# The queue that loads x and stores the result: ScalarE's instead of the sync engine's

**Profiler page.** The page is one execution under the profiler, slowest core; times in us unless marked ns, Lnnn a source line. Parts: engine busy times, 40 slices in busy tenths (PEclk is TensorE's granted clock), DMA queues, the critical chain, the costliest instruction groups (busy, mean ns, idle before and its releaser), DMA issues.

```text
span 746.1 us, 18717 instructions
## 1 busy us (share of the span) xinstructions
PE 675.9 (91%) x6332; PEld 361.5 (48%) x6332; DVE 627.5 (84%) x930; ACT 428.8 (57%) x581; POOL 579.5 (78%) x665
## 2 busy tenths in 40 slices
PE   5899766889998999999999999999999999999886
PEld 4789523444444444444444444444444444455432
DVE  2688658999887999998999899988898899989852
ACT  3453445676555666666565666566666666644520
POOL 3146567699887989989998999899999998966543
PEclk9999988999999999999999999999999999999998
DMA  8463399999999999999999999999999999999972
GB/s 273 181 167 116 83 160 170 190 205 201 214 203 219 222 221 217 225 212 220 220 221 205 215 219 220 210 221 219 219 225 217 216 215 200 195 201 175 184 148 84
DMA packets 427908, 147.91 MB, mean 198 GB/s; under 512 B 413792, under 2 KB 415456, under 8 KB 427744
## 3 DMA queue, kind: packets, MB, share of 16 engines
q1 hardware_dynamic: 427872, 147.44, 96.6%
HBM read 26.28 MB, written 16.78 MB: 58 GB/s over the span
## 4 chain that ended last, share of the span: by engine, by line
SPq 22%; PE 22%; DVE 18%; DMA 15%; issue 12%; POOL 8%; ACT 3%; DVEq 1%; POOLq 0%; ACTq 0%
DMA rows<-in_x_dram 6%; PE ps_ffn L1080 6%; SPq L355 6%; PE ps_proj L1069 5%; PE ps_q L1044 5%; DMA n2T<-n_parts 5%; SPq L341 4%; SPq L348 4%; DVE o_parts L675 4%; SPq L306 4%; DVE most L808 3%; SPq L312 3%; POOL n_parts L383 2%; DMA raw<-in_L_xattn_Wv_dram 1%; DVE rows L792 1%
## 5 line engine op out<-in xcount | busy, mean ns | idle before, releaser
L1080 PE MATMUL ps_ffn<-ffn,n2T 128*128 128x512 f16 x768 | 178.4, 382 | 23.8 <-DMA n2T<-n_parts 21.4
L383 POOL TENSOR_TENSOR n_parts<-n,n_parts 128x512 f16<-128x512 f32 x128 | 155.2, 1229 | 42.5 <-ACT n_parts L477 42.5
L1069 PE MATMUL ps_proj<-WoT,oT 128*128 128x512 f16 x768 | 177.9, 382 | 8.6 <-DMA oT<-o_parts 8.6
L1044 PE MATMUL ps_q<-WqT,n1T 128*128 128x512 f16 x768 | 181.6, 387 | 2.3 <-DVE q_sum L802 2.1
L578 ACT ACTIVATE prob<-shifted,factors 128x1024 f32<-128x1024 f32 x64 | 73.5, 1149 | 191.3 <-DVE shifted L814 191.3
L1080 PEld LDWEIGHTS ps_ffn<-ffn,n2T 128*128 128x128 f16 x768 | 71.2, 98 | 129.4 <-DMA n2T<-n_parts 38.9
L433 POOL TENSOR_TENSOR rows<-rows,bias_rows 128x512 f32 (+1 forms) x64 | 113.3, 1770 | 0.0
L1069 PEld LDWEIGHTS ps_proj<-WoT,oT 128*128 128x128 f16 x768 | 71.0, 98 | 86.8 <-DMA oT<-o_parts 8.0
L1044 PEld LDWEIGHTS ps_q<-WqT,n1T 128*128 128x128 f16 x768 | 71.1, 99 | 85.4 <-issue 9.6
L842 DVE SCALAR_TENSOR_TENSOR prob_parts<-prob,prob_parts 128x1024 f16<-128x1024 f32 x64 | 92.1, 1440 | 4.2 <-ACT prob_parts L584 4.2
L477 ACT ACTIVATE n_parts<-n 128x512 f16<-128x512 f32 x128 | 79.7, 622 | 8.1 <-DMA n1T<-n_parts 5.4
(11 more groups left out here) (136 smaller groups left out, 835.1 us busy)
## 6 DMA issues: line engine op xcount, KB each, us to landing
rows<-in_x_dram SPq DMA_DIRECT2D x32, 512.0 KB, 4.1
out_dram<-rows SPq DMA_DIRECT2D x32, 512.0 KB, 3.4
key_stack<-ffn SPq DMA_DIRECT2D x12, 128.0 KB, 2.8
raw<-in_ctx_dram SPq DMA_DIRECT2D x1, 1024.0 KB, 6.0
raw<-in_L_xattn_Wk_dram SPq DMA_DIRECT2D x4, 256.0 KB, 7.6
raw<-in_L_xattn_Wv_dram SPq DMA_DIRECT2D x1, 1024.0 KB, 10.4
wide<-cos_sin_dram SPq DMA_DIRECT2D x1, 1024.0 KB, 12.4
raw<-n_L_ffn_w_freq_real_dram SPq DMA_DIRECT2D x2, 512.0 KB, 9.2
```

The lines of the kernel that those rows point to most:

```text
L383: return pool.tensor_tensor(to, whole, high, ALU.subtract)
L1044: last = pe.matmul(ps_q[:], n1T[:, t % 2, left, c], WqT[:, right, :, c, :], start=(c == 0 and i == 0), stop=(c == C - 1 and i == 2))
L1069: last = pe.matmul(ps_proj[:], oT[:, t % 2, left, c], WoT[:, right, :, c, :], start=(c == 0 and i == 0), stop=(c == C - 1 and i == 2))
L1080: last = pe.matmul(ps_ffn[:], n2T[:, t % 2, left, c], ffn[:, right, c], start=(c == 0 and i == 0), stop=(c == C - 1 and i == 2))
```

**Starting point.**

| | before |
|---|---|
| time, median of 3 runs | 745.59 us (742.12 to 746.33) |
| the profiled execution: its time, its span | 747.91 us, 746.1 us |
| TensorE matmul busy (PE) | 675.9 us, 91% |
| VectorE (DVE) | 627.5 us, 84% |
| GpSimd (POOL) | 579.5 us, 78% |
| ScalarE (ACT) | 428.8 us, 57% |
| the one hardware queue of all DMAs | 96.6% of 16 engines' span |
| chain that ended last | SPq 22%, PE 22%, DVE 18%, DMA 15%, issue 12%, POOL 8%, ACT 3% |

**Task.**

```python
def layernorm(x): return (x - mean(x)) / sqrt(var(x) + 1e-5)        # over the last axis

q = layernorm(x) @ Wq.T + bq                     # (8, 1024, 512)
k, v = ctx @ Wk.T + bk, ctx @ Wv.T + bv          # (8, 64, 512)
probs = softmax(q_h @ k_h.T / sqrt(32))          # for each of 16 heads
x = x + concat(probs @ v_h) @ Wo.T + bo
z = layernorm(x)
x = x + real(ifft(fft(z) @ (w_real + 1j * w_imag))) + bias
```

**Patch.** The functions `load` and `store` go, waits and all, from the sync engine's program to ScalarE's. On the sync engine they were the first two stages of a step, ahead of its transposes; on ScalarE they are the last two, behind its nine stages of arithmetic. The first loads are issued from ScalarE's first stage, after `split_values`. The waits of the two norms take the form with a constant wait ahead of two register waits.

```diff
@@ sync engine
-            def store(b, t):
-                if t % TG == TG - 1:
-                    group = t // TG
-                    due(sp, (y_made, at(b, t) + 1), alone=True)
-                    sp.dma_start(out_groups[b * GROUPS + group], rows[:, slot_of(b, group)]).then_inc(y_out[group % GROUPS], 16)
-            def load(b, t):
-                ...
-            step = staged((-8, load), (8, store), (4, turn_o), (-4, turn_n1), (-1, turn_q), (6, turn_n2),
+            step = staged((4, turn_o), (-4, turn_n1), (-1, turn_q), (6, turn_n2),
                           (1, turn_p))
@@ ScalarE
-                due(act, (x_shift, rounds(b, t) + 1))
-                due(act, (n1_lo, at(b, t) - 1))
+                due(act, (x_shift, rounds(b, t) + 1), (n1_lo, at(b, t) - 1), alone=True)
...
-                due(act, (x2_shift, at(b, t) + 1))
-                due(act, (n2_lo, at(b, t) - 1))
+                due(act, (x2_shift, at(b, t) + 1), (n2_lo, at(b, t) - 1), alone=True)
...
+            def store(b, t):
+                if t % TG == TG - 1:
+                    group = t // TG
+                    due(act, (y_made, at(b, t) + 1))
+                    act.dma_start(out_groups[b * GROUPS + group], rows[:, slot_of(b, group)]).then_inc(y_out[group % GROUPS], 16)
+            def load(b, t):
+                if t % TG == 0:
+                    group = t // TG
+                    if t == 0 and isinstance(b, int):
+                        act.wait_ge(cols_lo, 8)
+                        act.wait_ge(kv_lo, 1)
+                    if t == TPB and isinstance(b, int):
+                        act.wait_ge(weight_turned, 32)
+                    before = group - RING
+                    due(act, (y_out[before % GROUPS], (b + before // GROUPS + 2) * 16))
+                    act.dma_start(rows[:, slot_of(b, group)], x_groups[b * GROUPS + group]).then_inc(x_in[group % GROUPS], 16)
             step = staged((-5, first_norm), (-1, place_keys), (1, exponentials), (1, p_high), (-5, n1_high), (6, second_norm),
-                          (6, n2_high), (3, o_high), (-2, q_high))
+                          (6, n2_high), (3, o_high), (-2, q_high), (-8, load), (8, store))
...
             split_values()
+            for k in range(-8, -5):
+                step(0, k)
             spectrum_odd(5)
```

**Outcome.** Slower: a run takes 8.8% more time than it did.

The changed kernel takes 809.46 us (median of 4 runs, 806.6 to 816.56) and the kernel before, on the same chip, 745.29 us (742.12 to 746.33): a ratio of 1.0883, 95% interval 1.0806 to 1.096. The change costs 64 us.

What follows compares the result with a forecast made beforehand. TensorE, VectorE and the sync engine's issuing ran close together; the moved load closes a ScalarE-VectorE loop, two tiles 21.9 us instead of 19.3, 68 us over about 26 pairs, plus 0 to 3 us for first loads: 811 us, 778 to 842.

Steps and rivals of the forecast that it cites:

- The main way in which the time is lost: On ScalarE the load stands behind the last part of q, issued 2.9 us later, while VectorE's next step begins by reading it.
- The sum of the loop: ScalarE and VectorE: 3.7 + 5.2 + 0.1 + 4.1 gives 13.1 us even step, plus 8.8 odd: two tiles 21.9 us, not 19.3.
- The landing: Load of x: data lands 4.1 us after issue, a term of the 13.1 us even step.
- The relief of the sync engine gives nothing back.: Sync engine: 64 issues, some 35 us, taken off gain nothing, as VectorE's wait then ends last in each pair.
- The strongest way to the other side: Loads not queued behind transposes land in about 2.6 us, the freed sync engine shortens turns; near 730 us; chance of faster 0.06.
- The number of pairs: Whole kernel: the longer two tiles recur over about 26 pairs, 68 us in all.
- the first pairs as slack: Start of the kernel: the first pairs have slack, so the loss is some less than 68 us.
- The 0 to 3 us for later first loads: Start of the kernel: first loads come a few microseconds later on ScalarE, worth 0 to 3 us.

**Why the prediction was right, and where it was off.**

The forecast was 811 us, between 778 and 842, slower. The kernel takes 809.46 us, 745.29 before. The main way in which the time is lost was forecast rightly; that the number is met within 2 us is luck in part, as its terms were off in both directions.

**The main cause is the place of the load in ScalarE's program.** It stands behind arithmetic that cannot begin until VectorE, in the same step, has made `shifted`; and VectorE's next step begins with the operation that reads the loaded rows. With the load moved to the front of ScalarE's step, and all else as in the changed kernel, the time is 768.65 us, 40.8 us less, and VectorE's wait for loads goes from 108.9 to 8.8 us. With the load put last in the sync engine's step instead, on the one old queue, it is issued 14.83 us after the even step's start, and the kernel takes 966.55 us. So it is the late issue and not the second queue that makes this part.

**The sum of the loop.** Steps alternate: in an even one a load is issued, and the odd one after it begins with VectorE reading the loaded rows. It was forecast that an even step would take 3.7 us to the end of `shifted`, 5.2 us of ScalarE's arithmetic and 0.1 us to the issue, then 4.1 us to landing, 13.1 in all; and an odd step 8.8 us; so two tiles 21.9 us instead of 19.3. Measured in the mean: 7.89 us to the issue, 5.10 us from there until VectorE starts, 12.99 in all; 8.54 us for the odd step; 21.42 us from tile 16 to 62 for two tiles, 19.41 before. The 13.1 us came out because two errors cancel, which is luck. The issue was put 1.1 us too late, behind the end of the last activation of the step. In the trace of the changed kernel one issue starts at 435.73, ahead of the activation that stands before it in the program, which runs from 436.10 to 436.71. The Trainium skill (page "Perfetto Trace Analysis", section "Sequencer Loop") says that a sequencer pushes an engine instruction into a queue and reads on; by that, the load's issue does not wait for arithmetic that is only queued, and the trace agrees, by 0.37 us here and by 0.32 to 0.88 us in all 25 loads from 150 us on. The landing was put 1.0 us too short: 4.1 us was the median of loads in one queue with the transposes; in the changed kernel the median landing is 4.5 us over all loads and the mean 4.84 us from tile 16 on, and 5.10 us pass until VectorE starts. Why a load lands later there was not separated; with the load alone on ScalarE the mean was 4.47 us.

**"The relief of the sync engine gives nothing back."** It gave nothing back, but the reason is another: there was no relief. Between 200 and 600 us the sync engine spent 15.24 us for each pair of tiles on issuing the ten transposes, and 1.08 on the bulk transfers. In the changed kernel the bulk transfers cost it nothing, but the ten transposes take 17.32 us: 2.1 us more, for 1.1 us saved. An issue beside a bulk transfer takes longer: that of q's turn takes 2.33 us in the mean in the changed kernel, 1.29 before.

**The store.** The sum had no term for its move: it was treated as free, and indeed nothing soon waits for it. With the store alone moved to the end of ScalarE's step the kernel takes 764.1 us beside 747.66, a ratio of 1.0214; and with only the load moved it takes 799.15 us, against 809.46 with both. So its place does matter. Where the load stays on the sync engine, it delays the row of turns behind it, whose last issue is the load: from the turn of o to the next load it was 9.67 us with the store alone moved, 8.60 before. With the store in the middle of the sync engine's own step, one queue as before, the kernel takes 766.95 us. So the moment alone can cost as much, in one queue. Whether the second queue has a part in it where ScalarE issues the store is open: there the issue of q's turn takes 2.21 us right behind a store, 1.56 behind one on the sync engine. In the changed kernel the load is not in that row, and the store's 10 us lie elsewhere: with the load alone moved two tiles take 21.07 us, with both 21.42, and the difference is in the stretch from the load's issue until VectorE starts (4.74 and 5.10 us), not in the issue's moment (7.86 and 7.89 us).

**The strongest way to the other side**, loads that land in 2.6 us once they no longer stand behind transposes, did not come about: the median landing went from 4.1 to 4.5 us, and the fastest of the 32 loads took 3.2 us. The Trainium skill (page "DMA: Bandwidth & Descriptors", section "Issuing engines are not separate DMA queues") says that DMAs of all issuing engines run on the same 16 DMA engines and interleave, so that a second issuer saves only issue time. On the shared engines the trace agrees: before, one queue held 96.6% of the 16 engines' span, 721 us; after, two hold 76.2 and 14.6%, together 734 us of a longer one. Of issue time the sync engine saved 1.1 us for each pair of tiles, and lost 2.1 us again on the transposes.

**The number of pairs.** The forecast took 26 pairs at 2.6 us, 68 us, and the first pairs as slack. Over the 23 pairs from tile 16 to 62 the loss is 46 us, 2.0 for each, and 14.3 us more were lost before tile 16. So the loss of a pair was put too high and that of the first pairs too low, and this cancels too. The 0 to 3 us for later first loads did not show: VectorE began on tile 0 at 74.38 us, 74.69 before.

**What stays open.** With the load early on ScalarE and the store late there, 21 us remain (768.65 beside 747.66). The waits of the norms are excluded (747.18 us with these alone). The store's late place may explain some 16 of the 21, its loss alone, but early load and early store were not tried together. The load and the store go out 0.7 us apart there, and whether their burst or the second queue lengthens the turns' issue was not separated.

**What to carry to other kernels.**

Before a DMA is moved to another engine's program, find the place that it takes there: what must be done ahead of it, and whether that hangs on the engine that will wait for the data. If it does, the two engines form a loop whose length is arithmetic plus landing time, and a free share of 43% on the new engine is worth nothing. Moving an issue off a busy issuer need not relieve it either: here the issues of the transposes beside a bulk transfer took longer. So let bulk transfers go out where the issuer waits in any case, and place what reads the data far enough behind the load.

**What was not expected of the hardware.**

- Issuing a DMA is no fixed cost. The same transpose, q's turn, took from 1.23 to 4.02 us to issue in the kernel before (the longest at 115 us), and with a bulk transfer in flight, in the same queue or another, its mean between 200 and 600 us rose: 1.28 to 1.30 us without one right ahead, 1.56 behind a store in the same queue, 2.21 behind a store in ScalarE's, 2.88 behind a load and a store in ScalarE's.
- A DMA issue on ScalarE started ahead of arithmetic that stands before it in the program, by 0.37 us in the pair shown.
- TensorE's clock fell behind an idle stretch. In the changed kernel the products of the frequency layer for one tile waited 2.67 us for their transpose and began at 433.71. From 434.55 to 437.96 us the granted clock was 0.50 of full, the lower level of 1.2 GHz, and then 1.00 again. The windows (bounds, length, busy us and matmuls, granted clock, DMA share by the packets that start in the window, GB/s):

```profile
430.00:433.70 3.70, 1.04 (x5) 1.00 0.97 186
433.70:436.00 2.30, 2.29 (x8) 0.68 1.13 213
436.00:438.20 2.20, 2.20 (x14) 0.55 1.35 166
438.60:442.00 3.40, 3.40 (x47) 1.00 1.04 233
```

The twelve matmuls of that tile took 4.45 us where others took 2.76. For 12 of the 64 tiles they took more than 4 us, for one before. Over the kernel the group went from 178.4 to 195.4 us busy, and the kernel's mean clock from 0.983 to 0.959. VectorE's waits for these products came to 16.2 us, 14.3 before, so this is a consequence of the slower loop and hardly a cause of it.
